# Fillers on TensorE around the score rounds, and new orders on four engines

**Trace summary.** The page is one execution under the profiler, slowest core; times in us unless marked ns, Lnnn a source line. Parts: engine busy times, 40 slices in busy tenths (PEclk is TensorE's granted clock), DMA queues, the critical chain, the costliest instruction groups (busy, mean ns, idle before and its releaser), DMA issues.

```text
span 150.5 us, 2240 instructions; the slowest of 8 cores (146.0 to 150.5 us)
## 1 busy us (share of the span) xinstructions
PE 120.8 (80%) x861; PEld 73.9 (49%) x861; DVE 124.8 (83%) x145; ACT 110.1 (73%) x124; POOL 37.3 (25%) x58
## 2 busy tenths in 40 slices
PE   0029999479987739999999899988999999976750
PEld 0014489144653115444455454337999999522210
DVE  3305359898999997998949999989999999999942
ACT  3632274999743995887998999988999999990000
POOL 3000400401910172124121414341332442330000
PEclk9999999977999995555589999999999999999996
DMA  4799998520899999977756486899689879989001
GB/s 140 184 293 313 362 306 315 185 111 0 125 311 292 168 270 261 321 209 139 265 173 126 144 356 195 265 287 327 244 154 311 281 127 365 237 248 228 16 0 70
DMA packets 10427, 32.82 MB, mean 218 GB/s; under 512 B 1328, under 2 KB 2608, under 8 KB 10288
## 3 DMA queue, kind: packets, MB, share of 16 engines
q0 software_dynamic: 7344, 26.74, 62.1%
q1 hardware_dynamic: 3072, 5.94, 12.3%
HBM read 27.69 MB, written 0.26 MB: 186 GB/s over the span
## 4 chain that ended last, share of the span: by engine, by line
DVE 41%; PE 19%; DMA 18%; issue 12%; SPq 4%; ACT 1%; POOL 0%; DVEq 0%; POOLq 0%
DVE w_all L376 11%; DMA w_all<-codes 10%; DMA scales_sb<-scales 8%; PE ps L548 7%; DVE w_all L381 7%; DVE piece_max L417 6%; DVE ring L364 5%; PE ps L553 4%; DVE ring L368 4%; PE ps L621 4%; DVE ring L361 3%; DVE piece_max L419 2%; SPq L187 1%; PE ps L508 1%; PE ps L706 1%
## 5 line engine op out<-in xcount | busy, mean ns | idle before, releaser
L249 ACT ACTIVATE ring<-ring 128x1024 f32<-128x1024 f32 x42 | 44.4, 1056 | 8.8 <-DVE ring L361 8.8
L249 ACT ACTIVATE w_all<-w_all 128x1024 f32<-128x1024 int32 (+1 forms) x42 | 44.3, 1054 | 2.7 <-DVE ring L364 2.7
L381 DVE SCALAR_TENSOR_TENSOR w_all<-w_all,scales_sb 128x1024 f32<-128x1024 f32 x21 | 25.6, 1221 | 0.2 <-DMA scales_sb<-scales 0.2
L376 DVE TENSOR_TENSOR w_all<-ring,w_all 128x1024 f32<-128x1024 f32 x21 | 25.5, 1221 | 0.2
L692 PE MATMUL ps<-x1T,w_all 128*128 128x128 f32 x224 | 25.5, 276 | 0.2
L692 PEld LDWEIGHTS ps<-x1T,w_all 128*128 128x128 f32 x224 | 25.2, 192 | 0.8 <-ACT x1T L341 0.6
L320 ACT ACTIVATE probs<-ps 128x1024 f32<-128x1024 f32 (+1 forms) x20 | 18.0, 956 | 7.4 <-PE ps L569 7.4
L548 PE MATMUL ps<-kT,q_zero 32*128 32x512 f32 (+1 forms) x96 | 19.8, 704 | 4.4 <-DVE piece_max L417 2.2
L553 PE MATMUL ps<-q_zero,kT 32*128 32x64 f32 (+7 forms) x128 | 18.7, 522 | 4.3 <-DVE piece_max L417 2.4
L361 DVE TENSOR_SCALAR ring<-w_all 128x1024 f32<-128x1024 int32 x21 | 14.5, 690 | 9.3 <-DMA w_all<-codes 9.2
L211 POOL DMA_DIRECT2D w_all<-codes x18 | 11.6, 669 | 41.6 <-DVE ring L364 26.6
(11 more groups left out here) (64 smaller groups left out, 104.4 us busy)
## 6 DMA issues: line engine op xcount, KB each, us to landing
scales_sb<-scales POOLq DMA_DIRECT2D x21, 512.0 KB, 6.2
w_all<-codes POOLq DMA_DIRECT2D x18, 512.0 KB, 7.4
ring<-ring POOLq DMA_DIRECT2D x9, 512.0 KB, 6.0
xT_sb<-xT SPq DMA_DIRECT2D x4, 512.0 KB, 9.4
w_all<-codes SPq DMA_DIRECT2D x3, 512.0 KB, 9.2
wq_sb<-wq SPq DMA_DIRECT2D x1, 1024.0 KB, 13.7
wo_sb<-wo POOLq DMA_DIRECT2D x1, 1024.0 KB, 16.7
wkv_sb<-wk SPq DMA_DIRECT2D x1, 256.0 KB, 5.4
```

The costliest lines, as they stand in the source:

```text
L249: act.activation(of, source, ACT.Prelu, bias=b, scale=a, alpha=alpha).then_inc(term_d, 1)
L376: dve.tensor_tensor(w_all[:, n, :], wide(n), w_all[:, n, :], ALU.add).then_inc(sum_d, 1)
L381: dve.scalar_tensor_tensor(w_all[:, n, :], w_all[:, n, :], OFFSET, scales[:, n % NSCALE, :], ALU.add, ALU.mult).then_inc(scaled_d, 1)
```

**Starting point.**

| what | value |
|---|---|
| time, median of 2 runs | 153.11 us (151.92 to 154.3) |
| profiled execution, its own time | 152.28 us |
| its span on the slowest core (7) | 150.5 us |
| spans of the 8 cores | 146.8, 149.8, 148.0, 146.0, 148.1, 150.4, 147.7, 150.5 us |
| mean granted clock of the 8 cores | 0.955, 0.920, 0.936, 0.957, 0.921, 0.931, 0.945, 0.912 |
| busy, core 7: PE, DVE, ACT, POOL | 80%, 83%, 73%, 25% |
| chain that ended last | DVE 41%, PE 19%, DMA 18%, issue 12% |

**Task.**

```python
q, k, v = x @ Wq, ...            # 32 heads of 16; k and v have 8 heads
scores = where(causal, -inf, q @ k.T)
ctx = softmax(scores / 4) @ v
x = layernorm(x + ctx @ Wo + bo)
W = NF4_CODE[codes] * absmax     # gate, up (1792 x 512), down (512 x 1792)
x = layernorm(x + (silu(x @ Wg.T) * (x @ Wu.T)) @ Wd.T)
```

**Patch.** Eight fillers stand ahead of the first round of maxima. Behind each of the two groups of transposes stand four more, which write the banks of the next round, and wait until these are free. All four lists are replaced: the same rounds and blocks in another order (for example m13 now shares its turn with s3, m14 with s4 and m15 with s5, and c0 follows them).

```diff
--- before.py
+++ after.py
@@ -486,10 +486,10 @@
         @block.tensor
         def _(pe):
 
-            def keep_warm(n):
+            def keep_warm(n, bank=BK_WARM):
 
                 for _ in range(n):
-                    pe.matmul(ps[:, BK_WARM, :], warm[:, 0:P], warm[:], start=True, stop=True)
+                    pe.matmul(ps[:, bank, :], warm[:, 0:P], warm[:], start=True, stop=True)
 
             pe.wait_ge(warm_d, 1)
             keep_warm(WARM)
@@ -656,7 +656,8 @@
                     mm.then_inc(attn_s, 1)
 
             pe.wait_ge(masks_in, 32)
-            for turn in PE_ORDER:
+            keep_warm(BEFORE_ROUNDS)
+            for i, turn in enumerate(PE_ORDER):
                 kind, k = turn[0]
                 if kind in "ms":
                     score_rounds(turn)
@@ -664,6 +665,9 @@
                     project_v(k)
                 elif kind == "t":
                     transpose_max(k)
+                    following = next(turn[0] for turn in PE_ORDER[i:] if turn[0][0] in "ms")
+                    slot_free_again(pe, *following)
+                    keep_warm(BEHIND_MAXIMA, banks(*following))
                 elif kind == "c":
                     context_unit(k)
                 elif kind == "n":
@@ -708,19 +712,20 @@
             mm.then_inc(down_s, 1)
 
 
-ACT_TERMS = (6, 4, 2, 11, 1, 0, 0, 5, 1, 2, 4, 0, 7, 1, 0, 0, 0, 0, 0, 1, 0, 1, 0, 0, 0, 0, 2, 3, 2, 1, 8, 6, 7, 8, 1)
-
-DVE_PLAN = ("cccaac", "acaccc", "cc", "c", "c", "", "", "", "", "", "a", "", "a", "", "accaac", "c", "", "cs", "ca",
-            "a", "scca", "cc", "", "", "asascsca", "csascsaa", "scsc", "c", "caacscsaascca", "caccsacsa", "ccascsca",
-            "asaasa", "sas")
-
-POOL_PLAN = "ccccsmccscocxmscscmsccmssscsscsmscscmscssmscsmssms"
+ACT_TERMS = (6, 2, 12, 1, 3, 0, 0, 4, 2, 3, 3, 0, 7, 1, 0, 0, 0, 0, 0, 1, 1, 0, 0, 0, 0, 0, 2, 3, 2, 1, 6, 9, 14, 0,
+            1)
+
+DVE_PLAN = ("cccac", "aaccaccc", "cc", "", "", "", "", "", "c", "a", "", "", "a", "", "cca", "a", "c", "cas", "cca",
+            "as", "cca", "cc", "", "a", "assccasc", "scasascc", "assc", "c", "saacacasscacc", "caasaccs",
+            "ccascscaas", "asa", "asas")
+
+POOL_PLAN = "ccccssmscoccccmcsmsccmsscxsscsscmsscsmcscmsssmssms"
 
 MERGED = tuple(range(4,21,2))
 
 PE_ORDER = (
-    "m0+m1 m2+m3 v4 m4 m5 m6 m7 v5 m8+m9 v6 v7 m10 t0 s0+s1 s2 m11 m12+m13 c0 s3 s4 m14 m15 s5 m16 c1 s6+s7 "
-    "m17 m18+m19 c2 c3 s8 t1 s9 s10+s11 s12 s13 c4 s14+s15 c5 n0 s16+s17 n1 c6 s18+s19 c7 c8 c9")
+    "m0+m1 m2 v4 m3 m4 m5 m6 v5 m7 m8+m9 v6 v7 m10 t0 s0+s1 m11 s2 m12 m13+s3 c0 s4+m14 s5+m15 m16 s6+s7 c1 "
+    "m17 m18+m19 s8 c2 c3 t1 s9 s10+s11 s12 s13 c4 s14+s15 n0 c5 s16+s17 n1 c6 s18+s19 c7 c8 c9")
 PE_ORDER = [tuple((r[0], int(r[1:])) for r in turn.split("+")) for turn in PE_ORDER.split()]
 
 COPY_AT = (3, 6)
@@ -728,6 +733,8 @@
 AHEAD = 4
 
 WARM = 0
+
+BEFORE_ROUNDS, BEHIND_MAXIMA = 8, 4
 
 IDLE = (3, 10, 2)
```

**Estimate beforehand.** VectorE was taken as the limit overall, TensorE at low clock on core 7 between 56 and 80 us. 153.1 + 0.7 (fillers) - 1.9 (idle returned) - 0.6 (paired rounds) = 151.3 us, range 148.7 to 154.0, 8 in 10.

**After the run.** New time over old: 0.9794, so faster.

| | before | after |
|---|---|---|
| time, median | 153.56 us (10 runs, 151.92 to 154.74) | 150.40 us (11 runs, 149.53 to 151.58) |
| ratio after to before | | 0.9794, 95% interval 0.9745 to 0.9843 |
| span of the slowest core, profiled execution | 150.5 us | 149.1 us |
| spans of the 8 cores, profiled execution | | 146.6, 146.4, 146.3, 145.2, 148.5, 149.1, 145.9, 146.2 us |
| mean granted clock of the 8 cores | | 0.966, 0.954, 0.963, 0.962, 0.934, 0.934, 0.964, 0.952 |

The kernel became 2.1% faster, about 3.2 us. The interval of the ratio reaches to both sides of 2%, so whether the gain is over 2% is open. The profiled executions differ by only 1.4 us, because the one of before (152.28 us) was near the fast end of its kernel.

The account below looks back on a forecast made before the run.

Parts of the forecast that it names:

- VectorE as the limit: Whole span: VectorE limits at 83% busy, with 41% of the chain running through it.
- The stretch: Core 7, 56 to 80 us: TensorE binds at low clock, VectorE idles 3.7 us; about half, 1.9 us, returns.
- The fillers: At 0.25 us each, eight ahead make the first maxima 0.7 us late; the first four fit a wait, costing nothing.
- The new order: Only it can close the gaps near 56 us; low stretches get shorter, 1.9 us returns, plus 0.6 us from pairing.
- closing gaps: Gaps that VectorE's maxima leave in TensorE near 56 us (1.44 us at 56.53); shorter low stretches return 1.9 us.
- paired rounds: Rounds paired in the new order shorten TensorE's waits, giving a further 0.6 us.
- The sum: Whole kernel: 153.1 + 0.7 - 1.9 - 0.6 = 151.3 us.
- The spread of the cores: Slowest core, mean clock 0.912, takes 150.5 us; fastest, at 0.957, takes 146.0 us; cited as supporting the clock's cost.
- The rival: Low clock moves elsewhere and VectorE's new list waits for DMA or ScalarE, some 1.5 us: 155.3 us; no separate chance.

Follow-up runs that it names:

- the repeat: The whole change run once more, unedited, beside other kernels on a second chip, against the kernel before: 151.76 us, ratio 0.9753 (0.9685 to 0.9821).

**Why the prediction was right in its direction and its range, and too small in its sum.**

The main cause: before the change TensorE's granted clock fell to half speed (1.2 GHz) for parts of the time between 28 and 52 us, and VectorE, the busiest engine, then waited for TensorE's results. The mean clock was 0.82 between 28 and 40 us (7 of 8 cores low) and 0.90 between 40 and 52 us (4 low). It fell behind stretches where TensorE waited (up to 2.75 us ahead of the first maxima and then 1.88 us more between rounds), though not in every core: behind waits of 1.04 and 1.88 us core 4 was at 0.86 and core 2 at 1.00. With the change the two stretches are at 1.00 and 0.98, and the time falls from 153.56 to 150.40 us.

That the clock does this is shown by two kernels. With the lists of before kept and only the 16 fillers added, which do no work, the ratio was 0.979, that of the whole change. With the first maxima held back by a wait and no product, the clock between 28 and 40 us was 0.70 and the ratio 1.007. The new lists alone gave 0.982 and the whole change, on another chip, 0.975: the two parts overlap. Both do away with the early fall, but that can't be the whole overlap, as the eight fillers ahead, which also do away with it, gave only 0.6% with the old lists.

The Trainium skill ("TensorE: Matmul & The Clock Gate", Part 1, on the clock gate) says that the throttled clock is the default and that activity releases it. The runs agree on the activity: 1.9 us of unread products took the clock between 28 and 40 us from 0.82 to 1.00 in the mean, and a later start without products left it at 0.70. They do not bear out the default: the profile gives 1.00 for the first 8 us, in which no core of the kernel before runs a product.

Where the wait went: VectorE's idle time between 28 and 80 us fell from a mean of 2.8 to 0.8 us (in cores 0 to 3 alone, from 2.2 to 0.5 us). It fell from 1.0 to 0.2 us between 28 and 40 us, stayed at 0.1 us between 40 and 52 us, and fell from 1.8 to 0.5 us between 52 and 80 us. So a low clock between 40 and 52 us is paid behind 52 us, if at all: before the change the four cores that were low there idled 1.2 to 2.3 us later, and three of the other four 0.9 us. Behind 80 us VectorE's idle time rose from 6.5 to 7.2 us, which gives some of the gain back.

- VectorE as the limit, and its idle time under a slow TensorE as what can be won: right. Over nine profiled kernels the ratio mostly follows the idle time between 28 and 80 us, from 1.0074 at 4.3 us to 0.9753 at 0.8 us, with some disorder among those between.
- The stretch, core 7 between 56 and 80 us with 3.7 us of idle time, of which 1.9 us were to return: right as to where VectorE waits, too small in size, and wrong as to the clock. After the change no core idles more than 1.0 us there, so 2.7 us or more of the 3.7 us returned. The mean clock between 52 and 80 us hardly rose (0.81 to 0.83); what is gone is the one very low core (0.63 before, none below 0.78 after). Such a core, at 0.53 to 0.63, is in each of the four traces with the old lists and fewer than 16 new fillers, and in none of the six others. The low clocks that the change does away with are earlier, between 28 and 52 us, and the prediction did not look at the clock there.
- The fillers, put at a cost of 0.7 us for the eight and at nothing for the fours: this step was wrong. The prediction held that they can only cost, as none stands near 56 us. Alone they took the time from 155.38 to 152.21 us. The delay is real (first maxima at a mean of 28.3 us before and 28.8 us after, 27.9 us with the new lists and no filler), and a start 1.3 us later without fillers did cost 0.7%, about 1.1 us. But VectorE's idle time between 24 and 40 us fell from 1.5 to 0.3 us with the whole change. With the new lists alone it was 0.1 us, so the fillers may cost up to some tenths of a microsecond there; no such cost shows in the times. The four fillers behind the first transposes took 1.03 us of a wait that was there, as predicted.
- The new order, put at 1.9 us for closing gaps and 0.6 us for paired rounds, 2.5 us together: alone it gave 1.8%, 2.7 us, so the size was near. It is partly luck, as the means were others. The mean clock rose between 28 and 40 us (0.82 to 1.00), fell between 40 and 52 us (0.90 to 0.83) and hardly changed behind 52 us (0.81 to 0.82). And a part is not the clock: in cores with the same clock of 0.88 between 52 and 80 us, VectorE idled 0.9 us with the old lists and 0.1 us with the new ones. Two kernels with nearly the same clock in all three stretches (1.00, 0.84, 0.79 and 1.00, 0.83, 0.82) point the same way: the old lists with the eight fillers gave 0.9944, the new lists without a filler 0.9822. These ran on two chips, and with all 16 fillers the lists add little (0.979 without them, 0.975 and 0.979 with them), so how much of the gain they bring by other means than the clock is open.
- The sum, a change of -1.8 us, where -3.2 us was measured: the fillers' 0.7 us should not have been charged, and the fillers' gain was left out. The 3.2 us that they give alone can't simply be added, as the gains of fillers and order overlap.
- The spread of the cores was seen, and not put into the sum. On the chip of the repeat, over 14 executions of the kernel before and 4 of the whole change, the mean core went from 149.6 to 148.2 us, 1.4 us, but the slowest from 152.6 to 149.6 us, 3.0 us. Half of the gain in the time, which the slowest core sets, is that the cores lie closer together: 1.4 us from mean to slowest, where it was 3.0 us.
- The rival, that low clock moves elsewhere: it did in a part of the change. With the old lists and the eight fillers alone, the low stretch moved on to 40 to 52 us (mean 0.84, from 0.90), and the gain was 0.6%. The whole change escaped it by having fillers at both places.

Whether the whole is better than either half is not settled: 0.975, 0.979 and 0.982 have intervals of about 0.007 to either side. Nor is it known whether both groups of four fillers are needed, as they were never tried apart.

**What to carry to other kernels.**

Where TensorE works in bursts between waits, read the granted clock of every core by stretches, not the mean and not the slowest core alone: here the falls differed from core to core, the cores lay 3.0 us apart from mean to slowest, and the slowest sets the time. Unread products are cheap while they lie in a wait that is there anyway (here 4.0 us of them, in a kernel that became faster), but one sparse place filled can push the fall to the next, so look at the next place too. Reordering real work into the waits can give nearly as much (here 1.8% against 2.1%). To tell the clock from the shift in time, hold the start back by a wait of about the same length and leave the products out.

**What the runs showed of the hardware that was not expected.**

A granted clock between the two levels stood for more than 20 us. With all fillers and the old lists, core 0, in the gate and up products:

```profile
core 0: us, PE busy (x) PEld busy (x) DVE busy (x) ACT busy (x) POOL busy (x), PEclk, DMA share, GB/s
...
104.00:112.00 8.00, 8.00 (x63) 8.00 (x62) 8.00 (x10) 7.97 (x9) 3.67 (x5) 0.81 1.02 274
112.00:120.00 8.00, 8.00 (x63) 8.00 (x62) 8.00 (x10) 8.00 (x10) 3.71 (x4) 0.81 0.85 219
120.00:128.00 8.00, 8.00 (x63) 8.00 (x62) 8.00 (x11) 8.00 (x10) 2.12 (x4) 0.81 1.03 244
```

It is 0.81 in each stretch, and 63 products run in 8 us where core 2 of the same execution, at 1.00, ran 74. Core 1 was at 0.81 too, and the kernel with the new lists and the fours shows it on two cores as well. The Trainium skill ("TensorE: Matmul & The Clock Gate", Part 1) states a limit of 13/16, 0.81, for a whole die once three of its cores run dense products. The value agrees; here cores 0 and 1 showed it and cores 2 and 3 of the same die did not. In core 0 VectorE stayed busy 8.00 of 8 us under it; what it cost in time was not measured.
